# A four-layer transformer block on one core's queries: q and k laid out by small DMAs in place of matmuls, loads split, a new order of work

### What does this kernel compute?

```python
# layer 0 (layers 1 and 2 alike, with causal mask / grouped keys)
h = modulate(rmsnorm(x, norm1_w), sh_msa, sc_msa)
q, k, v = (h @ qkv_w.T).reshape(B, N, 3, H, D) ...
q = rope(rmsnorm(q, q_norm_w)); k = rope(rmsnorm(k, k_norm_w))
attn = softmax(einsum('bnhd,bmhd->bhnm', q, k) * D ** -0.5)
x = x + g_msa * (einsum('bhnm,bmhd->bnhd', attn, v) @ proj_w.T + proj_b)
x = x + g_mlp * (silu(h2 @ w1.T) * (h2 @ w3.T)) @ w2.T      # layer 0's MLP
# layer 3
x = x + gate * (gelu(norm @ ssm_w1 + b1) @ ssm_w2 + b2);  x = x + gate2 * (gelu(norm2 @ ff_w1 + b) @ ff_w2 + b)
```

### Which lines change?

Layer 0's q of query tiles 1 to 3, and layer 1's q and k of chains 2, 3 and 4, are written into `qx` and `kx` by DMAs from `parts`, one per slot and half of the heads: 12 a side, 84 in all, from SyncE's queue. For this the columns of q and k are ordered by half of the heads, then dimension, then head. GpSimd blanks the slots beforehand, and one more DMA writes the rows of ones. The loads of `wada0` and `row_vecs` are cut in two. `max_parts` uses another VectorE operation, and `gated(0)` waits for the first of them. HEAT puts matmuls that nothing reads ahead of 33 stages; before, WARM put two of 512 columns ahead of chain 8's stages. The points of the plan are new.

```diff
 CHAIN_AT = {
-    2: [136, 142, 147, 150, 156, 156, 156, 165, 165, 175, 179, 179, 203, 208],
-    3: [169, 171, 173, 179, 185, 185, 187, 188, 200, 204, 215, 221, 232, 259],
-    4: [201, 204, 206, 209, 212, 212, 214, 221, 222, 224, 227, 240, 242, 239],
+    2: [144, 144, 147, 153, 156, 156, 156, 164, 165, 174, 179, 179, 197, 206],
+    3: [169, 171, 171, 182, 182, 185, 187, 193, 199, 205, 214, 219, 240, 257],
+    4: [201, 204, 206, 208, 212, 212, 214, 221, 227, 234, 234, 234, 246, 246],
...
 MAX_AT = [
...
-    [187, 188, 188, 188, 192, 192, 197, 197, 199, 200, 201, 202, 206, 206, 207, 207],
+    [199, 199, 199, 199, 200, 200, 201, 202, 202, 202, 202, 202, 206, 206, 209, 209],
...
 REP_AT = {
-    2: [185, 185, 186, 189, 190, 191, 197, 197],
-    3: [222, 223, 226, 231],
-    4: [245, 250, 251, 255],
-    5: [361],
...
+    5: [362],
...
+LAY_AT = {
+    1: [36, 37, 38, 38],
+    2: [179, 179, 179, 179, 180, 180, 180, 186],
+    3: [222, 223, 224, 225, 228, 230, 231, 234],
+    4: [246, 247, 247, 247, 248, 248, 249, 250],
+}
+LAY_DMAS = 2 * len(Q_SLOTS)
...
-WARM = {8: 2}
-HEAT = [0, 0, 0, 0, 0, 0]
+HEAT = {
...
+    ('oT', 7): 4, ('out', 7, 1): 4, ('hT', 7, 1, 1): 0, ('up', 7, 1, 0): 1, ('up', 7, 1, 1): 5, ('down', 7, 1): 0,
...
+    ('rep', 7, 2, 'q', 1): 1, ('max', 8, 0): 7, ('max', 8, 1): 2, ('max', 8, 2): 4, ('max', 8, 3): 7,
...
+}
...
-            sp.dma_start(wada[0][:, :, :], t_in["wada0"].rearrange("p (c f) -> p c f", f=D)).then_inc(ld_ada[0], 16)
+            sp.dma_start(wada[0][:, 0:2, :], ada0[:, 0:2, :]).then_inc(ld_ada_first, 16)
...
             for s in ORDER:
-                if s[0] == "max_rows":
+                if s[0] == "lay":
+                    m, l, side, e, k = s[1:]
+                    if s in FIRST_LAY:
+                        sp.wait_ge(lo_ready, SPLITS[(m, l)] + 1)
+                    if s == FIRST_LAY[0]:
+                        sp.wait_ge(blank, 1)
+                    if s == FIRST_LAY[1]:
+                        sp.wait_ge(blank, 4)
+                        sp.dma_start(kx[1][MAX_ROW0:MAX_ROW0 + 2 * MAX_ROWS, :, :], ones16[:, :, :]).then_inc(ones_in, 16)
+                    qw, kw = widths(m, l)
+                    if l == 0:
+                        src, c, n = 128, 128, N - 128
+                    else:
+                        src, c, n = (0 if side == "q" else qw), first_token(m, l), kw
+                    for slot in range(3 * k, 3 * k + 3):
+                        part = (Q_SLOTS if side == "q" else K_SLOTS)[slot]
+                        r = HD * (SLOT0[e] + slot)
+                        sp.dma_start((kx if side == "k" else qx)[l % 2][r:r + HD, :, c:c + n],
+                                     parts[m % 2][HALF * e:HALF * e + HALF, part, src:src + n]).then_inc(laid[(m, side)], 16)
+                elif s[0] == "max_rows":
...
+            pool.memset(qx[0][:, :, 128:N].bitcast(f32), 0.0).then_inc(blank, 1)
...
                 pool.wait_ge(gates_ready, l // 2 + 1)
+                if l == 0:
+
+                    pool.wait_ge(nmax_ready, 1)
...
+                    if s[1] == 1:
+                        pool.memset(qx[1][:, :, :].bitcast(f32), 0.0).then_inc(blank, 1)
+                        pool.memset(kx[1][:, :, :].bitcast(f32), 0.0).then_inc(blank, 1)
+                        pool.memset(ones16[:, :, :], 1.0).then_inc(blank, 1)
...
-                    link(nc.vector.tensor_scalar(hi, found, 1.0, None, ALU.mult))
+                    link(nc.vector.tensor_tensor(hi, found, found, ALU.max))
...
+                        if (m, side) in laid and t > 0 or m in LAY_AT and l > 0:
+                            if (m, side) not in known:
+                                known.add((m, side))
+                                pe.wait_ge(laid[(m, side)], 16 * LAY_DMAS)
...
                 elif s[0] == "heat":
...
+                    for _ in range(HEAT[s[1:]]):
+                        mm(st[v % ST_BANKS][:, 0:256], ident16[:, :], lay["k"][:, 0, 0:2, :].rearrange("k p m -> k (p m)"),
                            start=True, stop=True)
```

More of the change, by code:

```diff
@@ L107 @@
 CHAIN_AT = {
[7 rows of a table removed]
[7 rows of a table added]
 }
-TICK_AT = [54, 90, 126, 162, 214, 237, 276, 305, 404]
+TICK_AT = [54, 90, 126, 162, 216, 237, 276, 305, 404]
 MAX_AT = [
[9 rows of a table removed]
[9 rows of a table added]
 ]
 TICK_BATCH = 2
-FOLD_LAG = [4, 2, 3, 4, 6, 3, 6, 3, 3]
+FOLD_LAG = [4, 2, 3, 1, 2, 2, 6, 1, 5]
 REP_AT = {
-    2: [185, 185, 186, 189, 190, 191, 197, 197],
-    3: [222, 223, 226, 231],
-    4: [245, 250, 251, 255],
-    5: [361],
-    6: [383],
-    7: [388, 393, 395],
-}
+    5: [362],
+    6: [384],
+    7: [387, 387, 387],
+}
+LAY_AT = {
[4 rows of a table added]
+}
+LAY_DMAS = 2 * len(Q_SLOTS)
@@ L142 @@
 REP_START = {
-    ('k', 0): 30, ('q', 0): 34, ('k', 1): 38, ('k', 2): 24, ('k', 3): 42, ('k', 4): 44, ('q', 1): 40, ('k', 5): 45,
-    ('k', 6): 48, ('k', 7): 51, ('q', 2): 43, ('q', 3): 57, ('q', 4): 74, ('q', 5): 95, ('q', 6): 106, ('q', 7): 105,
-}
-WARM = {8: 2}
-HEAT = [0, 0, 0, 0, 0, 0]
-START_AT = [
[L154 to L162, removed]
@@ new lines @@
+    ('k', 0): 29, ('q', 0): 31, ('k', 1): 31, ('k', 2): 35, ('k', 3): 42, ('k', 4): 44, ('q', 1): 44, ('k', 5): 48,
+    ('k', 6): 47, ('k', 7): 51,
+}
+HEAT = {
+    ('modcol',): 0, ('hT', 0, 0, 0): 0, ('hT', 1, 0, 0): 0, ('qk_rows', 1): 0, ('gates', 1): 0, ('mods',): 0,
[5 rows of a table added]
+    ('rep', 7, 2, 'q', 1): 1, ('max', 8, 0): 7, ('max', 8, 1): 2, ('max', 8, 2): 4, ('max', 8, 3): 7,
+    ('max', 8, 4): 6, ('max', 8, 5): 0, ('max', 8, 6): 6, ('max', 8, 7): 2, ('oT', 8): 3, ('out', 8, 2): 8,
+    ('hT', 8, 2, 1): 4, ('up', 8, 2, 0): 1, ('up', 8, 2, 1): 0, ('down', 8, 2): 4, ('hT', 8, 3, 0): 4, ('ssm', 8): 2,
+    ('ssm_out', 8, 3): 6, ('hT', 8, 3, 1): 3, ('up', 8, 3, 0): 1, ('down', 8, 3): 3,
+}
@@ new lines @@
+START_AT = [
+    (('condition',), 0), (('stats', 0), 0), (('norm', 0, 0, 0), 2), (('stats', 1), 4), (('modcol',), 4),
+    (('hT', 0, 0, 0), 4), (('norm', 1, 0, 0), 6), (('hT', 1, 0, 0), 6), (('angles',), 8), (('sines',), 10),
+    (('qk_rows', 0), 10), (('qk_rows', 1), 12), (('qk_scale', 0), 12), (('rope', 0), 12), (('qk_scale', 1), 14),
+    (('rope', 1), 14), (('qk_rms',), 14), (('qk_unit', 0), 14), (('qk_unit', 1), 14), (('gates', 0), 13),
+    (('gates', 1), 25), (('mods',), 13), (('build',), 16), (('exp_table',), 15), (('split', 0, 0), 16),
+    (('split', 1, 0), 16), (('mid', 0, 0), 18), (('mid', 1, 0), 18), (('evacuate',), 26), (('v', 0, 0), 53),
+    (('zeros', 1), 8), (('gated', 0), 73), (('bias', 0, 0, 0), 73), (('bias', 1, 0, 0), 74), (('gated', 1), 75),
+    (('gated', 2), 79), (('gated', 3), 98),
@@ L163 @@
 ]
-WARMED = ("oT", "out", "hT", "up", "down", "split", "v", "ssm", "ssm_out")
 def chain_stages(m):
@@ L208, in put @@
             plan[point].append(("bias", *stage[1:]))
-        if stage[0] in WARMED and stage[1] in WARM:
-            plan[point].append(("warm", *stage))
+        if HEAT.get(stage, 0):
+            plan[point].append(("heat", *stage))
     for s, p in START_AT:
@@ L228, in make_plan @@
         put(at + 2 * n + 2 + FOLD_LAG[j], "fold", j)
+    for m, at in LAY_AT.items():
+        units = [(side, e, k) for side in ("kq" if m > 1 else "q") for e in range(2) for k in range(2)]
+        for at_unit, unit in zip(at, units, strict=True):
+            put(at_unit, "lay", m, NEXT[m], *unit)
     for m, at in CHAIN_AT.items():
@@ L232, in make_plan @@
                 put(p, *stage)
+                continue
+            if m in LAY_AT:
                 continue
@@ L252, in rank @@
 def rank(s):
+    if s[0] == "heat":
+        s = s[1:]
     if s[0] == "max":
@@ L273 @@
 LAST_REP = {s[1]: s for s in ORDER if s[0] == "rep"}
+FIRST_LAY = [next(s for s in ORDER if s[0] == "lay" and s[1] == m) for m in sorted(LAY_AT)]
 def order(name):
@@ L415, in program @@
         kx = [sb(f"kx{i}", [128, PLACES, N], bf16) for i in range(2)]
+        ones16 = sb("ones16", [2 * MAX_ROWS, PLACES, N], bf16)
         vx = [sb(f"vx{i}", [128, TT * H, HD + 1]) for i in range(2)]
@@ L431, in program @@
         ld_cond, ld_pos, ld_col, ld_row, ld_sel = sem("ld_cond"), sem("ld_pos"), sem("ld_col"), sem("ld_row"), sem("ld_sel")
+        ld_ada_first, ld_qk_row = sem("ld_ada_first"), sem("ld_qk_row")
         ld_ada = [sem(f"ld_ada{l}") for l in range(LAYERS)]
@@ L454, in program @@
         max_loaded = [sem(f"max_loaded{i}") for i in range(2)]
+        blank, ones_in = sem("blank"), sem("ones_in")
+        laid = {(m, side): sem(f"laid_{side}{m}") for m in LAY_AT for side in ("kq" if m > 1 else "q")}
         st_full, exp_done, pv_done, o_ready = sem("st_full"), sem("exp_done"), sem("pv_done"), sem("o_ready")
@@ L526, in _ @@
             sp.dma_start(cond[:, :], t_in["cond"]).then_inc(ld_cond, 16)
-            sp.dma_start(wada[0][:, :, :], t_in["wada0"].rearrange("p (c f) -> p c f", f=D)).then_inc(ld_ada[0], 16)
+            sp.dma_start(pos[:, :].rearrange("p (t c) -> p t c", c=3),
```

(91 more changed lines are left out.)

### What does the profiler show before the change?

One profiled execution on the slowest core, in us unless ns is written; L12 is line 12 of the kernel. 1 busy time (PEld: TensorE's weight loads), 2 busy tenths in 40 slices (PEclk: granted clock), 3 DMA queues, 4 the chain that ended last, 5 costly groups with the idle time before them and its releaser, 6 DMA issues.

```text
span 240.6 us, 6064 instructions; the slowest of 8 cores (235.2 to 240.6 us)
## 1 busy us (share of the span) xinstructions
PE 199.7 (83%) x2360; PEld 132.7 (55%) x2360; DVE 147.5 (61%) x392; ACT 140.2 (58%) x292; POOL 46.0 (19%) x96
## 2 busy tenths in 40 slices
PE   0592996999999889799798899998879768995945
PEld 0492741766766566576576676666459532342613
DVE  4569779697889975355777985881533548602031
ACT  6483572588788648555254557779754531584231
POOL 3546196000000103000141120332401000000021
PEclk9995598699999999999889999999965955599799
DMA  5898000000000000000000000000000000000000
GB/s 115 258 300 271 3 1 1 3 3 1 3 3 3 3 0 6 0 3 0 4 0 3 3 3 3 3 3 3 0 0 0 3 0 0 5 1 0 3 1 11
DMA packets 6174, 6.19 MB, mean 26 GB/s; under 512 B 1709, under 2 KB 5122, under 8 KB 6018
## 3 DMA queue, kind: packets, MB, share of 16 engines
q1 hardware_dynamic: 6146, 5.81, 8.4%
HBM read 5.67 MB, written 0.07 MB: 24 GB/s over the span
## 4 chain that ended last, share of the span: by engine, by line
PE 64%; DVE 17%; issue 7%; ACT 6%; POOL 3%; DMA 2%; SPq 1%; DVEq 0%; ACTq 0%; POOLq 0%
PE o_acc L1129 11%; PE spare L1248 10%; PE smax L1080 8%; PE st L1109 6%; DVE nmax L888 6%; PE spare L1295 4%; PE spare L1259 3%; PE spare L1210 2%; PE spare L1062 2%; PE st L1104 2%; DMA wada<-in_wada 2%; POOL rstd L622 2%; PE spare L1270 2%; PE spare L1195 2%; PE smax L1168 2%
## 5 line engine op out<-in xcount | busy, mean ns | idle before, releaser
L888 DVE TENSOR_REDUCE nmax<-smax 128x1 f32<-128x512 f32 (+3 forms) x144 | 78.0, 594 | 16.1 <-PE smax L1080 9.2
L675 ACT ACTIVATE probs<-st 128x512 f32<-128x512 f32 x120 | 64.9, 593 | 11.8 <-PE st L1109 7.3
L1080 PE MATMUL smax<-kx,qx 64*128 64x512 bf16 (+3 forms) x144 | 41.3, 383 | 3.7 <-DVE nmax L888 2.6
L1129 PE MATMUL o_acc<-probs,vx 128*9 128x128 f32 x960 | 39.1, 278 | 1.2 <-POOL probs L651 0.9
L622 POOL TENSOR_TENSOR rstd<-ve,minus_half 128x1 f32<-128x1 f32 (+1 forms) x17 | 10.4, 609 | 127.8 <-DVE ve L856 81.7
L1109 PE MATMUL st<-qx,kx 64*128 64x128 bf16 x416 | 32.5, 219 | 0.2 <-ACT probs L675 0.2
L1129 PEld LDWEIGHTS o_acc<-probs,vx 128*9 128x9 f32 x960 | 19.7, 90 | 11.6 <-issue 2.5
L1109 PEld LDWEIGHTS st<-qx,kx 64*128 64x128 bf16 x416 | 21.0, 95 | 5.0 <-ACT probs L675 1.7
L1080 PEld LDWEIGHTS smax<-kx,qx 64*128 64x128 bf16 x144 | 11.6, 95 | 21.7 <-DVE nmax L888 9.6
L867 DVE TENSOR_TENSOR x<-spare,x 128x128 f32<-128x128 f32 (+1 forms) x16 | 5.2, 324 | 24.6 <-PE spare L1295 18.3
L1248 PE MATMUL spare<-parts,lay_k 128*128 128x128 bf16 (+2 forms) x114 | 17.9, 289 | 2.2 <-ACT parts L764 0.8
(11 more groups left out here) (136 smaller groups left out, 290.4 us busy)
## 6 DMA issues: line engine op xcount, KB each, us to landing
wada<-in_wada SPq DMA_DIRECT2D x4, 384.0 KB, 9.4
row<-in_row_vecs SPq DMA_DIRECT2D x1, 1024.0 KB, 8.3
wqkv<-in_wqkv SPq DMA_DIRECT2D x3, 192.0 KB, 8.4
wup<-in_wup SPq DMA_DIRECT2D x2, 256.0 KB, 6.8
wdown<-in_wdown SPq DMA_DIRECT2D x2, 256.0 KB, 7.6
wup<-in_wup SPq DMA_DIRECT2D x1, 341.0 KB
qx<-max_rows SPq DMA_DIRECT2D x18, 4.0 KB
x<-in_x SPq DMA_DIRECT2D x2, 128.0 KB, 2.8
```

The source lines that it names most:

```text
L675: nc.scalar.activation(probs[:, v % PROB_SLOTS, :], st[v % ST_BANKS][:, :], ACT.Exp, scale=SCALE).then_inc(exp_done, 1)
L888: nc.vector.tensor_reduce(nmax[:, n % NMAX_SLOTS, c:c + 1], smax[i % MAX_BANKS][:, 0:max_keys(j)], AX.X, ALU.max, negate=True).then_inc(sm ...
L1080: last = mm(smax[i % MAX_BANKS][:, 0:n], qx[l % 2][rows_, h % PLACES, q_slice(j)], kx[l % 2][rows_, k_place(l, h), 0:n], start=True, stop= ...
L1129: last = mm(o_acc[VW * r:VW * r + HD + 1, 128 * g:128 * g + 128], vx[l % 2][:, H * kt + R * g + r, :], probs[:, v % PROB_SLOTS, 128 * r:12 ...
```

### What were the times without the change?

| | us |
|---|---|
| time, median of 3 (243.3 to 250.82) | 243.62 |
| profiled execution | 242.32 |
| span of its slowest core, 3 | 240.6 |
| busy of that span: TensorE (PE) | 199.7 |
| VectorE (DVE) / ScalarE (ACT) / GpSimd (POOL) | 147.5 / 140.2 / 46.0 |
| layout matmuls of chain 2 (256 tokens) into layer 1, first to last | 98.2 to 112.1 |
| layout matmuls of chain 4 (128 tokens) into layer 1, first to last | 140.4 to 145.8 |

### What was expected?

The prediction took TensorE to bound the kernel from 40 to 160 us and summed 243.6 - 4 (DMAs) - 1.5 (split load) - 1.5 (maxima conversion) - 2.5 (clock) = 234 us, with a range of 226 to 243 us.

### Did it help?

Change in run time: +5.1%.

The changed kernel took 256.14 us (255.4 to 256.84) against 243.49 us for the kernel before in the same runs: a ratio of 1.051, interval 1.046 to 1.056. It is slower by 12.65 us. In the profiled execution of the kernel before, cores 0, 2 and 3 took 239.6 to 240.6 us at a mean clock of 0.894 to 0.907 and the other five 235.2 to 237.2 us at 0.913 to 0.920, so core 4 of before stands beside the slowest core where it matters.

A forecast was written before the change was run, and what follows sets the result against it.

The forecast's parts named there:

- TensorE bounds layer 0, and layout units taken off it come back as time: From 40 to 160 us TensorE bounds the kernel; layout units of 0.78 us, six in the first layer, move to DMAs.
- All the DMAs together gain 4 of 17 us: Both layers' layout DMAs free about 17 us of TensorE; only 4 count as gained, since queries waiting for last DMAs stall.
- The way to a slower kernel: three chains late by 5 us each, 249 us: Second layer's 72 DMAs, 45 us of issue in one queue, come late; chance of over 2% slower 0.10.
- The start: 1.5 us by the split load, 1.5 us by the other operation for the maxima: At the start, the 4.68 us wait for modulation weights and 1.84 us conversion of first maxima shrink, gaining 1.5 us each.
- The added matmuls lift the clock and gain 2.5 us: From 160 to 220 us, extra matmuls in TensorE's idle stretches partly lift a clock of 5 and 6 tenths: 2.5 us.

### Why was the prediction wrong?

The main cause: laying out layer 1's q and k by 72 DMAs. Each occupies the issuing queue for about 0.65 us, so a chain's 24 take about 16 us after the last part is ready, and TensorE, which meets its work in a fixed order, stands at the first score that needs them. With these DMAs put back to matmuls, in the old order of layer 1, the kernel took 234.06 us; with them, in the same order, 272.53 us. These 38.5 us are in the main three waits of TensorE, one for each chain, of 17.1, 11.8 and 12.0 us. The new order, which holds the maxima back, softens this to 256.14 us, but is itself worse: with matmuls it takes 248.42 us, 14.4 us more than the old one. So of the change, layer 1's DMAs with the order they need cost 22.1 us (256.14 - 234.06), and the rest gains 9.4 us (243.49 - 234.06).

Point by point:

- *TensorE bounds layer 0, and layout units taken off it come back as time.* Right, for layer 0: with its six units of 0.78 us put back the kernel was 4.3 us slower (252.74 against 248.42 us). There the DMAs have time, and TensorE stays 8 and 9 tenths busy from 19 to 83 us. (From 40 to 160 us the page of before reads 7 tenths in two slices, too, and not 8 and 9 alone.)
- *All the DMAs together gain 4 of 17 us.* This is the step that failed. Layer 0 alone brought those 4 us. That leaves layer 1's DMAs at about nothing, and with the order they need they cost 22.1 us. The issue times were seen rightly (0.63 us forecast, 0.61 us measured and 0.65 us from one to the next; 15 us for a chain forecast, 16.1 us measured for chain 2), and also that the old layout matmuls stood spread among other work for 14 and 5.5 us. What was not done was to go on from there: chain 2's last part was ready at 92.9 us, its DMAs had landed at 111.4 us, and what stood in TensorE's order ahead of their first reader ran out at 101.3 us. A latency of 18.5 us has to be set against the 8.4 us of work that stands between, and not against the matmul time that it saves.
- *The way to a slower kernel: three chains late by 5 us each, 249 us.* This was given a small chance and has the right mechanism, and the waits' sum, 15 us, is nearly right; the time is 7 us short. In the changed kernel TensorE waited 10.3 us at chain 2 and 5.6 us at the other two, 15.9 us in sum. What it left out is the price of the new order, 14.4 us with matmuls, and TensorE's clock: with the wait of 10.3 us the granted clock fell and read 0.50 from 105 to 150 us, and from 120 to 140 us 17.66 us of 20 were busy at half speed. The Trainium skill, "TensorE: Matmul & The Clock Gate", section "HAM oscillation — how this bites in real kernels", says that a TensorE that waits for a DMA between bursts of matmuls is throttled, so that the next burst starts cold. These rows agree: 0.97 granted from 40 to 100 us, at or near 2.4 GHz, and 0.50, which is 1.2 GHz, after the gap.
- *The start: 1.5 us by the split load, 1.5 us by the other operation for the maxima.* Both waits shrank, but as time they are not shown in full. TensorE's first matmul on the modulation weights started at 6.03 us in place of 7.09, and the conversion of the first maxima took 0.17 us where the chain of before had 1.84. That long conversion stood on the three longest cores of before only, 0, 2 and 3, where it took 1.9 to 2.8 us; on the other five it took 0.2 to 0.4 us. On the three, job 0 ended at 56.3 to 57.5 us, on the five at 52.7 to 54.0, and in the changed kernel on all eight at 51.5 to 52.5. With layer 0 laid out by matmuls and the new start kept, the slowest core ended job 2 at 86.2 us, against 87.7 before: 1.5 us, where 3 were forecast. The operation and GpSimd's place were changed together, so which of them shortened the conversion is not shown.
- *The added matmuls lift the clock and gain 2.5 us.* Right, and a little small: without those ahead of chains 5 to 7 and the last maxima, the kernel took 3.3 us more (251.76 against 248.42 us), with the clock at 0.76 in place of 1.00 between the ends of jobs 7 and 8. With layer 0's 4.3 us this leaves 1.8 of the 9.4 us for the start and all the rest, if the parts add.

Why the new order is slow with matmuls is shown only in part. It moves job 4's maxima from point 187, among job 3's attention, to point 199 behind it. After job 3 ended, job 4's first scores came 16.1 us later in place of 11.3, and the clock between read 0.69 in place of 0.85. No gap like the 10.3 us stands before this fall: the clock read 1.00 from 94 to 110 us, where TensorE was busy for 13.3 us of 16 and idle for at most 2.3 us at a stretch, and 0.50 from 114 to 126 us. In the old order with matmuls TensorE was busy for 14.9 us of the same 16, and the scores came 11.7 us after job 3, at a clock of 0.80. Which of the moved points does this was not tried.

Issuing half of the DMAs from ScalarE did not help (258.51 us): SyncE's share went out in 8.8 us, but ScalarE's activations stood 7.9 us behind its own issues, and TensorE waited 10.3 us for ScalarE. The Trainium skill, "DMA: Bandwidth & Descriptors", section "Issuing engines are not separate DMA queues", says that starting DMAs from several engines saves only the sequencer's time to initiate them, usually small beside the DMA. Here it was not small: one issue held the queue for 0.61 of the 2.3 us from its start to landing, and a chain's 24 in a row for 16 us.

### What carries over to other kernels?

Replacing a matmul by DMAs replaces throughput by latency: count the issues, multiply by the time of one (0.65 us here), add the landing (about 2 us), and look in the trace for that much independent work ahead of the first reader; where it is there, as in layer 0, the move pays, where it is not, each chain pays the difference. When a new order comes with a change, run the old order with both variants: the four runs, matmuls or DMAs in either order, showed that 14.4 us belonged to the order, and that the other parts together were worth 9.4 us. A low DMA share (0.06 to 0.12 here) does not clear the DMAs; the queue that issues them has its own line in the chain of waits.

### What did the runs show of the hardware?

The issue of one of these DMAs held SyncE's queue for 0.61 us whether it moved 16, 32 or 48 KB (chains 3 and 4, chain 2, layer 0), so the queue's time goes by their number; fewer and larger ones were not tried. Issued from ScalarE one took 0.62 us, and ScalarE's activations stood still for 7.9 us while nine went out; SyncE's twelve took 8.8 us beside them in place of 7.9. The idle time of TensorE cost twice: 10.3 us of waiting, and then matmuls at 1.2 GHz, 16 of the products of probabilities and v in 0.97 us where the kernel before took 0.56 us, in a stretch where TensorE was 17.66 of 20 us busy. The clock also fell to 0.50 after a stretch at 1.00 whose longest idle time was 2.3 us, with the layout by matmul in the new order. And one VectorE conversion of 128 x 8 numbers took 1.9 to 2.8 us on three cores and 0.2 to 0.4 us on five, in the same execution; on the three it ended within 0.05 us of a run of GpSimd's work beside it.
